# A router woven into softmax attention: another way to compute its reciprocal root and its sigmoid

### What does this kernel compute?

```python
x = x + softmax_attention(layernorm(x), w_q, w_k, w_v, w_u, b_u)   # 16 heads of 64, causal
x = x + moe(layernorm(x), ...)                                     # 64 experts, 6 a token
x = x + linear_attention(layernorm(x), ...)
x = x + moe(layernorm(x), ...)

def layernorm(x):  return (x - mean(x)) / sqrt(var(x) + 1e-5)

def moe(x):
    scores = sigmoid(x @ router_weight.T)                  # tokens x 64
    _, top_idx = top_k(scores + expert_bias, 6)
    top_scores = take_along_axis(scores, top_idx)
    probs = top_scores / (sum(top_scores) + 1e-20)
    # the first CAP tokens of each expert, in token order, go through it, weighted by probs
    return experts(x, top_idx, probs) + gelu(x @ sw1.T) @ sw2.T
```

### What does the change do?

In the router woven into the attention the reciprocal root `1/sqrt(v)` becomes `exp(-0.5 ln v)`, both on ScalarE, and VectorE's reciprocal goes. The sigmoid becomes `1/(1 + exp(-x))`: ScalarE writes `exp(-x)` to a new tile, VectorE adds one and takes the reciprocal in four pieces of 128 elements a partition, at steps 2 to 5 of pair `r` = 4. The bank is free once the exponential has read it. Later pieces move: the drop and the mask to `r` = 5, keys and picks from `r` = 5 to 6, total, lists and merges into `r` = 7. The last batch keeps its sigmoid on ScalarE, but not its square root. The other layer norms and the router behind the linear attention are as before.

```diff
     def act_std(self, act, b):
         act.wait_ge(self.var_ready, b + 1)
         r = self.rstd[:, self.tiles(b)]
-        self.nc.scalar.activation(r, r, ACT.Sqrt).then_inc(self.std_ready, 1)
+        self.nc.scalar.activation(r, r, ACT.Ln).then_inc(self.log_ready, 1)
+        act.wait_ge(self.log_ready, b + 1)
+        self.nc.scalar.activation(r, r, ACT.Exp, scale=-0.5).then_inc(self.std_ready, 1)
 
     def dve_shift(self, dve, b):
         ts = self.tiles(b)
         dve.wait_ge(self.std_ready, b + 1)
-        self.link(dve, self.nc.vector.reciprocal(self.rstd[:, ts], self.rstd[:, ts]))
...
     def act_score(self, act, b, bank):
         act.wait_ge(self.logits_ready, b + 1)
         if b:
-            act.wait_ge(self.chosen_ready, b)
             act.wait_ge(self.biased_ready, b)
+        self.nc.scalar.activation(self.denoms[:, :, :], bank.rearrange("p (k e) -> p k e", k=BT), ACT.Exp, scale=-1.0)\
+            .then_inc(self.exps_ready, 1)
+
+    def act_score_last(self, act, b, bank):
+        act.wait_ge(self.logits_ready, b + 1)
+        act.wait_ge(self.chosen_ready, b)
+        act.wait_ge(self.biased_ready, b)
         self.nc.scalar.activation(self.scores[:, :, :], bank.rearrange("p (k e) -> p k e", k=BT), ACT.Sigmoid)\
             .then_inc(self.scored, 1)
+
+    def dve_sigmoid(self, dve, b, pieces, n):
+        if n == 0:
+            dve.wait_ge(self.exps_ready, b + 1)
+            self.link(dve, self.nc.vector.tensor_scalar(self.denoms[:, :, :], self.denoms[:, :, :], 1.0, None, ALU.add))
+            if b:
+                dve.wait_ge(self.chosen_ready, b)
+        ks = slice(n * BT // pieces, (n + 1) * BT // pieces)
+        ins = self.nc.vector.reciprocal(self.scores[:, ks, :], self.denoms[:, ks, :])
...
             def route_banks_read(pe, pair):
...
                 elif b >= 0 and r == 4:
-                    pe.wait_ge(route.scored, b + 1)
-                elif b >= 0 and r == 5:
+                    pe.wait_ge(route.exps_ready, b + 1)
+                elif b >= 0 and r == 6:
                     pe.wait_ge(route.keys_ready, b + 1)
...
-                elif r == 4 and i == 2:
+                elif r == 4 and 2 <= i <= 5:
+                    route.dve_sigmoid(dve, b, 4, i - 2)
+                elif r == 4 and i == 6:
                     route.dve_bias(dve, b)
-                elif r == 4 and i in (3, 4):
-                    route.dve_top(dve, b, i - 3)
-                elif r == 4 and i in (5, 6):
-                    route.dve_drop(dve, b, i - 5)
+                    route.dve_top(dve, b, 0)
                 elif r == 4 and i == 7:
+                    route.dve_top(dve, b, 1)
+                elif r == 5 and i in (1, 2):
+                    route.dve_drop(dve, b, i - 1)
+                elif r == 5 and i == 3:
                     route.dve_mask(dve, b)
-                elif r == 5 and i == 1:
+                elif r == 6 and i == 1:
                     route.dve_keys(dve, b, FREE[0])
-                elif r == 5 and i >= 2:
+                elif r == 6 and i >= 2:
                     route.dve_pick(dve, i - 2)
-                elif r == 6 and i == 1:
+                elif r == 7 and i == 1:
                     route.dve_total(dve, b)
-                elif r == 6 and i == 2:
-                    route.dve_lists(dve)
-                elif r == 6 and i >= 3:
-                    route.dve_merge(dve, i - 3)
-                elif r == 7 and i == 1:
-                    route.dve_merge(dve, 5)
-                elif r == 7 and i == 2:
-                    route.dve_keep(dve)
+                elif r == 7 and i >= 2:
+                    if i == 2:
+                        route.dve_lists(dve)
+                    route.dve_merge(dve, i - 2)
+                    if i == 7:
+                        route.dve_keep(dve)
```

More of the change, by code:

```diff
@@ L103, in __init__ @@
         self.std_ready = sem(f"std_ready_{tag}")
+        self.log_ready = sem(f"log_ready_{tag}")
+        self.denoms = sb(f"denoms_{tag}", [P, BT, E])
+        self.exps_ready = sem(f"exps_ready_{tag}")
         self.shift_ready = sem(f"shift_ready_{tag}")
@@ L201, in act_score @@
         if b:
-            act.wait_ge(self.chosen_ready, b)
             act.wait_ge(self.biased_ready, b)
+        self.nc.scalar.activation(self.denoms[:, :, :], bank.rearrange("p (k e) -> p k e", k=BT), ACT.Exp, scale=-1.0)\
[4 more added lines that the diff above has]
+        act.wait_ge(self.biased_ready, b)
         self.nc.scalar.activation(self.scores[:, :, :], bank.rearrange("p (k e) -> p k e", k=BT), ACT.Sigmoid)\
             .then_inc(self.scored, 1)
+    def dve_sigmoid(self, dve, b, pieces, n):
[6 more added lines that the diff above has]
+        ins = self.nc.vector.reciprocal(self.scores[:, ks, :], self.denoms[:, ks, :])
+        if n == pieces - 1:
+            ins.then_inc(self.scored, 1)
+        else:
+            ins.then_inc(self.step, 1)
+            self.n += 1
+            dve.wait_ge(self.step, self.n)
     def dve_bias(self, dve, b):
@@ L957, in _ @@
             route.act_copy_x(act, B - 1, LAST)
-            route.act_score(act, B - 1, LAST[0])
+            route.act_score_last(act, B - 1, LAST[0])
             def gelu(q):
@@ L1180, in route_pool @@
                     route.pool_normalise(pool, b)
-                elif b >= 0 and r == 5:
+                elif b >= 0 and r == 6:
                     route.pool_chosen(pool, b)
-                elif b >= 0 and r == 6:
+                elif b >= 0 and r == 7:
                     route.pool_weights(pool, b)
```

### Where does the old version spend its time?

The page is one execution under the profiler, slowest core; times in us unless marked ns, Lnnn a source line. Parts: engine busy times, 40 slices in busy tenths (PEclk is TensorE's granted clock), DMA queues, the critical chain, the costliest instruction groups (busy, mean ns, idle before and its releaser), DMA issues. The chain is left out here.

```text
span 1763.8 us, 34044 instructions
## 1 busy us (share of the span) xinstructions
PE 1609.9 (91%) x12558; PEld 1245.4 (71%) x12558; DVE 1184.4 (67%) x2430; ACT 906.9 (51%) x1953; POOL 656.8 (37%) x393
## 2 busy tenths in 40 slices
PE   4799999999999999999999999999887997658799
PEld 2577777777777777777777777777665775546677
DVE  4466776667667866766776776777644685568567
ACT  2466666666665666666666666666531202123110
POOL 1633445334444433544433454333337002042700
PEclk8899999999999999999999999999988998958899
DMA  3000000000000000000000000000412000030201
GB/s 88 1 11 6 6 6 6 11 6 6 18 6 6 16 6 6 6 18 6 10 12 6 6 6 18 10 6 12 107 32 54 1 1 10 1 97 6 54 5 44
DMA packets 49535, 32.25 MB, mean 18 GB/s; under 512 B 11616, under 2 KB 48224, under 8 KB 49120
## 3 DMA queue, kind: packets, MB, share of 16 engines
q1 hardware_dynamic: 47072, 25.37, 5.4%
q0 software_dynamic: 2304, 4.72, 1.1%
HBM read 21.69 MB, written 8.39 MB: 17 GB/s over the span
## 5 line engine op out<-in xcount | busy, mean ns | idle before, releaser
L936 ACT ACTIVATE probs<-S,negmax 128x640 f32<-128x640 f32 (+7 forms) x512 | 379.7, 742 | 359.7 <-DVE negmax L1105 355.7
L1105 DVE TENSOR_REDUCE negmax<-S 128x1 f32<-128x640 f32 (+7 forms) x512 | 386.3, 755 | 247.0 <-PE S L709 226.5
L706 PE MATMUL S<-wide 128*128 128x512 f32 (+3 forms) x1536 | 400.0, 368 | 16.4 <-POOL wide L1173 11.5
L726 PEld LDWEIGHTS TP<-ident,probs 128*128 128x128 f32 x2320 | 255.6, 141 | 157.2 <-issue 93.4
L726 PE MATMUL TP<-ident,probs 128*128 128x128 f32 x2320 | 354.9, 280 | 12.3 <-ACT PT L903 8.3
L1173 POOL TENSOR_TENSOR wide<-KT,wide 64x1024 fp32r<-64x1024 f32 x132 | 321.5, 2436 | 109.1 <-ACT wide L886 93.0
L739 PE MATMUL O<-PT,V 128*64 128x128 f32 x4668 | 311.6, 278 | 0.0
L1166 POOL TENSOR_TENSOR wide<-QT,wide 64x1024 fp32r<-64x1024 f32 x66 | 156.5, 2372 | 357.1 <-ACT wide L886 328.2
L1036 DVE COPY PT<-TP 128x512 f32<-128x512 f32 (+3 forms) x386 | 203.0, 554 | 128.5 <-PE TP L726 126.4
L706 PEld LDWEIGHTS S<-wide 128*128 128x128 f32 x1536 | 252.6, 191 | 46.3 <-issue 22.7
L739 PEld LDWEIGHTS O<-PT,V 128*64 128x64 f32 x4668 | 249.5, 136 | 20.4 <-issue 5.5
(11 more groups left out here) (246 smaller groups left out, 1976.4 us busy)
## 6 DMA issues: line engine op xcount, KB each, us to landing
wqk<-wqk_in SPq DMA_DIRECT2D x34, 128.0 KB, 2.1
table<-xn_f SPq DMA_DIRECT2D x8, 512.0 KB, 3.5
w<-w_in SPq DMA_DIRECT2D x8, 512.0 KB, 8.2
wu<-wu_in SPq DMA_DIRECT2D x33, 64.0 KB, 2.1
X<-x_in SPq DMA_DIRECT2D x4, 512.0 KB, 6.2
table<-weights_f SPq DMA_DIRECT2D x8, 256.0 KB, 2.6
out<-X SPq DMA_DIRECT2D x8, 256.0 KB, 2.3
keylow<-keyrow_in SPq DMA_DIRECT2D x2, 512.0 KB, 6.0
```

What stands on the lines that cost most here:

```text
L706: nc.tensor.matmul(S[h][:, a * P:b * P], Q2[:, u, h, i * P:(i + 1) * P], part[:, u, h, a * P:b * P], start=part is KH, stop=part is KL and ...
L726: last = nc.tensor.transpose(TP[n % 2][:, (k - a) * P:(k - a + 1) * P], probs[:, h, pi % 2, k * P:(k + 1) * P], ident[:, :])
L936: nc.scalar.activation(probs[:, h, i % 2, 0:w], S[h][:, 0:w], ACT.Exp, bias=negmax[:, i % 2, h:h + 1], accum_out=rowsum[:, u, i, h:h + 1]) ...
L1105: nc.vector.tensor_reduce(out=negmax[:, i % 2, h:h + 1], in_=S[h][:, 0:(i + 1) * P], op=ALU.max, axis=AX.X, negate=True).then_inc(max_read ...
```

### What were the times without the change?

| | before |
|---|---|
| median of three runs | 1770.92 us (1765.73 to 1770.97) |
| profiled execution: time, span | 1765.99 us, 1763.8 us |
| TensorE busy (matmul) | 1609.9 us, 91% |
| VectorE busy | 1184.4 us, 67% |
| ScalarE busy | 906.9 us, 51% |
| GpSimd busy | 656.8 us, 37% |
| mean granted TensorE clock | 0.959 |

### What was predicted before the run?

TensorE was taken to set the pace in the attention. Loads give back 5 us, less 2.7 us for added VectorE work and 0.5 us for shifted routing: about 2 us faster, forecast 1769 us, range 1761 to 1777 us.

### What happened to the run time?

The edit hardly moved the run time (+0.48%).

The changed kernel takes 1777.74 us (median of five, 1774.83 to 1779.76), the kernel before 1770.81 us in the same runs. The ratio is 1.0048, 95% interval 1.0032 to 1.0064: slower by 8.5 us, between 5.7 and 11.3 us. The two medians alone lie 6.9 us apart, inside that interval. The profiled execution took 1774.83 us.

The account below looks back on a forecast made before the run.

Parts of the forecast that it names:

- TensorE sets the pace and at most 14 us can be won: In the attention, TensorE's listed waits come to 4.8 us a batch, so three batches give back at most about 14 us.
- the loads give back about 5 us: Removing four ScalarE table loads a batch, around square root and sigmoid, saves about 1.6 us a batch, 5 us in all.
- Ln and Exp share a table: Supposed for the router's new root on ScalarE; if not, two of the four removed table loads a batch stay.
- a fifth of the added VectorE work reaches TensorE, 2.7 us in all: Of about 4.5 us a batch of reciprocals and addition on VectorE, 0.9 us a batch delays TensorE, 2.7 us in all.
- the order of the pieces costs at most 0.5 us: Routing shifted by a pair costs at most 0.5 us at the end, merge ending just before the last runs are copied.
- the last batch wins nothing from the new root: The last batch's square root had its table load in idle time, so replacing that root wins nothing there.
- The way named for a slower time: Reciprocals delay maxima one for one, 4.5 us in three batches, loads hidden except 1 us: near 1781 us; slower-by-0.3% chance 0.18.

### Why was the prediction wrong?

The forecast was 1769 us, no change; measured was 8.5 us slower (5.7 to 11.3). The main cause is VectorE's reciprocals of the sigmoid: with them left out, and everything else as changed, the 31 whole pairs of the attention took 1167.68 us in place of 1176.10 us. They cost 8.4 us, 2.8 us in each of three batches, and all of it stands in the one pair of heads that holds them. With them left out the whole kernel took 1768.73 us, no longer slower than before (ratio 0.9998, 0.9985 to 1.0011).

The account of the attention closes. Each step was measured on the step before it: the new order of the router's pieces alone adds 1.25 us (1169.75 to 1171.00); taking the loads off the sigmoid, with the new root and the addition of one, gives back 3.3 us (to 1167.68); the reciprocals add 8.4 us (to 1176.10). With 1.3 us in the tail the sum is 7.7 us, inside the measured interval.

Step by step:

- **That TensorE sets the pace and at most 14 us can be won: right, but too coarse.** TensorE was busy for 94 to almost 100% of the pair with the sigmoid before, after and without reciprocals, and a bound on what can be won says nothing of what can be lost. In the pair with the sigmoid TensorE was idle 1.5 us before, 2.5 us after, 0.15 us without reciprocals. It is TensorE's pace only as long as VectorE's maxima arrive in time, and in this pair VectorE worked without a pause for 22 us before and for 28 us after the change.
- **That the loads give back about 5 us: right in kind, too large.** The forecast took the wait for the sigmoid whole and half of the waits for two softmax exponentials, 1.6 us a batch. With all twelve loads taken out of the kernel before and nothing added, the attention was 3.45 us shorter, 1.2 us a batch, all around the sigmoid. The loads around the root were hidden: those pairs did not move by more than 0.05 us.
- **That Ln and Exp share a table, which the forecast supposed: not so here.** Each of the two loaded one in all four batches. Inside the attention that lost nothing, since those loads were hidden anyway.
- **That a fifth of the added VectorE work reaches TensorE, 2.7 us in all: this step failed.** Their busy time was judged well (3.8 us of reciprocals and 0.4 us of addition a batch, forecast 4.5). But 2.8 of 3.8 us arrived, three quarters. The forecast gave no row for the fifth, only that VectorE has idle time; over the pair that was so (busy 28.7 of 40.45 us before), but that idle time stands at the ends of the pair and not where the reciprocals were put. The work stands between two maxima of a step, and each exponential waits for a maximum: in the pair these waits came to 14.7 us with the reciprocals and 11.9 us without. Beside its own length it moves what comes after it on VectorE into the time of GpSimd's subtractions, where some instructions stand still: against the version without reciprocals the rounding at step 5 took 2.05 us in place of 0.69 and the bias 2.34 in place of 1.31, while another rounding stood 1.1 us less. Moving bias, searches and mask into the next pair, the bias and mask to where GpSimd rests, took back 1.0 us a batch; exchanging the rounding and the fourth reciprocal on top of that took back 0.5 us. How the remaining price divides between the reciprocals' own length and smaller shifts was not tried.
- **That the order of the pieces costs at most 0.5 us: too small.** It costs 1.25 us in the attention when it is the only change.
- **That the last batch wins nothing from the new root: it loses.** The square root's load stood in idle time, but the new exponential needs a load after the logarithm, between variance and shift: 1.97 us in place of 0.68.
- **The way named for a slower time was the right one in kind**: reciprocals delaying the maxima, with the loads mostly hidden. It took the delay one for one, 4.5 us a batch, and ended near 1781 us; 2.8 us a batch arrived. A slower time by over 0.3% had been given a chance of 18%.

On VectorE and GpSimd, the Trainium skill, "SBUF — State Buffer", section "Who interferes with whom", says that an instruction of VectorE with two SBUF inputs contends with a GpSimd instruction that reads SBUF, that one in a two-port mode, which copies and casts can enter, contends with GpSimd too, that the one issued second is blocked until the first is over, and that one with at most one SBUF input outside such a mode does not contend. The traces agree: the addition with two SBUF inputs and the cast ended 0.56 us behind the end of a subtraction, the reciprocal kept its 0.94 us beside one. In which mode the cast ran no row shows.

### What carries over to other kernels?

Weigh work that is put between two links of a chain (here maximum to exponential) nearly in full where the engine's timeline shows no pause, and not by its idle share over the stage; here three quarters of it arrived. Compare the length of the stage with and without the pieces that are there already. When work moves from one engine to another, look at what follows it on the receiving engine, and at whether that now falls beside an engine that it must wait for; the order of two instructions was worth half a microsecond a batch. Price table loads by the stage that waits for them, and read from a trace whether two functions share a table before counting a load away.

### What did the runs show of the hardware that was not expected?

- Ln followed by Exp came with a table load for each (1283 ns each, 4 of 4 times); in the three batches inside the attention ScalarE has only exponentials and copies around them.
- A VectorE addition with both inputs in SBUF, 128x512, took 0.68 us alone and up to 2.35 us beside GpSimd's subtractions; a cast of 64x1024 0.69 us alone and 2.05 us beside them. Each of these two, in the batch that was looked at, ended 0.56 us after a GpSimd instruction. The maxima and copies from PSUM and the reciprocal did not stretch.
- VectorE's reciprocal took 943 ns for 128 elements a partition, or 7.4 ns each, nine times the 0.81 ns of the addition of a constant (415 ns for 512).
